# Score matmuls of two attention units issued in turns into two PSUM banks

**Profile.** One profiled execution on the slowest core, in us unless ns is written; L12 is line 12 of the kernel. 1 busy time (PEld: TensorE's weight loads), 2 busy tenths in 40 slices (PEclk: granted clock), 3 DMA queues, 4 the chain that ended last, 5 costly groups with the idle time before them and its releaser, 6 DMA issues.

```text
span 724.4 us, 12557 instructions
## 1 busy us (share of the span) xinstructions
PE 666.1 (92%) x4882; PEld 520.8 (72%) x4882; DVE 374.6 (52%) x925; ACT 335.0 (46%) x954; POOL 74.4 (10%) x177
## 2 busy tenths in 40 slices
PE   0897898999989999999899999999999999999995
PEld 0564685766856776677678779798788787888883
DVE  3577835477384555745645263473451644472333
ACT  1275832366354325644623345644535534643632
POOL 2100000000000000000003032002020023002001
PEclk9999998998995999889999999999999999999997
DMA  8600000000000000300100500000000000000000
GB/s 252 233 2 1 1 1 2 1 0 1 2 1 1 1 1 2 131 1 1 60 1 1 175 1 1 10 2 0 8 2 1 8 9 1 9 2 1 2 0 23
DMA packets 12983, 17.19 MB, mean 24 GB/s; under 512 B 1431, under 2 KB 10750, under 8 KB 12798
## 3 DMA queue, kind: packets, MB, share of 16 engines
q1 hardware_dynamic: 12382, 14.82, 6.2%
q10 hardware_dynamic: 544, 1.57, 0.6%
HBM read 15.35 MB, written 1.05 MB: 23 GB/s over the span
## 4 chain that ended last, share of the span: by engine, by line
PE 81%; DVE 10%; ACT 4%; issue 2%; POOL 1%; DMA 1%; SPq 1%; POOLq 0%; ACTq 0%; DVEq 0%
PE bank L938 26%; PE bank L1091 12%; PE bank L929 11%; PE bank L946 10%; PE bank L1100 6%; PE bank L970 5%; PE bank L958 4%; PE bank L1001 3%; DVE pT_lo L706 1%; PE bank L972 1%; PE bank L960 1%; ACT pr L512 1%; DVE mx L700 1%; PE bank L963 1%; PE bank L1006 1%
## 5 line engine op out<-in xcount | busy, mean ns | idle before, releaser
L938 PE MATMUL bank<-w_ring,g 128*128 128x256 f32 (+1 forms) x544 | 153.0, 432 | 2.5 <-ACT g L481 1.5
L938 PEld LDWEIGHTS bank<-w_ring,g 128*128 128x128 f32 x544 | 103.2, 196 | 39.1 <-issue 27.4
L512 ACT ACTIVATE pr<-bank,mx 128x128 f32<-128x128 f32 x384 | 109.2, 381 | 36.6 <-DVE mx L700 36.3
L481 ACT ACTIVATE g<-bank 128x256 f32<-128x256 f32 (+2 forms) x136 | 56.3, 428 | 129.0 <-PE bank L929 55.8
L706 DVE TENSOR_TENSOR pT_lo<-bank,pT_hi 128x512 f16<-128x512 f32 x96 | 65.7, 686 | 52.3 <-ACT pT_hi L506 51.5
L1091 PE MATMUL bank<-g,w_ring 128*128 128x128 f32 x768 | 88.9, 276 | 1.1 <-ACT g L522 0.8
L1091 PEld LDWEIGHTS bank<-g,w_ring 128*128 128x128 f32 x768 | 87.3, 192 | 3.4 <-issue 3.3
L700 DVE TENSOR_REDUCE mx<-bank 128x4 f32<-128x512 f32 x96 | 65.0, 685 | 29.9 <-PE bank L972 19.0
L929 PE MATMUL bank<-cst,g 128*128 128x128 f32 (+1 forms) x344 | 60.3, 289 | 21.8 <-DVE g L748 8.9
L443 POOL TENSOR_SCALAR vare<-var 128x1 f32<-128x1 f32 x56 | 11.8, 210 | 583.8 <-ACT g L496 479.5
L506 ACT CAST pT_hi<-bank 128x512 f16<-128x512 f32 x96 | 57.4, 604 | 23.3 <-PE bank L929 22.8
(11 more groups left out here) (129 smaller groups left out, 872.6 us busy)
## 6 DMA issues: line engine op xcount, KB each, us to landing
w_ring<-in_L_xattn_W SPq DMA_DIRECT2D x2, 1024.0 KB, 9.6
x<-in_x SPq DMA_DIRECT2D x8, 128.0 KB, 4.5
w_ring<-in_L_xattn_W_gate SPq DMA_DIRECT2D x2, 512.0 KB, 4.4
w_ring<-in_L_xattn_Wkv SPq DMA_DIRECT2D x1, 1024.0 KB, 6.9
w_ring<-in_L_xattn_Wq SPq DMA_DIRECT2D x1, 1024.0 KB, 4.8
w_ring<-in_L_xattn_Wo SPq DMA_DIRECT2D x1, 1024.0 KB, 5.7
out<-x SPq DMA_DIRECT2D x8, 128.0 KB, 1.7
w_ring<-in_L_xattn_v_qkv ACTq DMA_DIRECT2D x1, 768.0 KB, 4.5
```

The costliest lines, as they stand in the source:

```text
L481: nc.scalar.activation(to, of(b), func, **kw).then_inc(gone(w, name), 1)
L512: i = nc.scalar.activation(m.pr[:, n % 2, h * P:(h + 1) * P], b[:, h * P:(h + 1) * P], exp, bias=m.mx[:, n % 3, h:h + 1])
L938: i = mm(b[:, 0:width], stationary, moving, start=k == 0, stop=k == len(pairs) - 1)
```

**Old kernel.**

| what | value |
|---|---|
| time, median of three (lowest, highest) | 732.15 us (722.95, 733.27) |
| time of the profiled execution | 726.3 us |
| its span in the profile | 724.4 us |
| TensorE matmuls busy | 666.1 us (92%), 4882 records |
| TensorE weight loads busy | 520.8 us (72%) |
| VectorE / ScalarE / GpSimd busy | 374.6 (52%) / 335.0 (46%) / 74.4 us (10%) |
| self scores, L958: matmuls busy, records | 41.8 us, 128 |
| media scores, L970: matmuls busy, records | 36.9 us, 256 |

**Computes.**

```python
def sdpa(q, k, v, causal):
    scale = 1.0 / np.sqrt(q.shape[-1])
    scores = jnp.einsum('bhqd,bhkd->bhqk', q * scale, k)
    if causal:
        mask = jnp.tril(jnp.ones((q.shape[-2], k.shape[-2]), dtype=bool))
        scores = jnp.where(mask, scores, jnp.finfo(jnp.float32).min)
    p = jax.nn.softmax(scores.astype(jnp.float32), axis=-1).astype(q.dtype)
    return jnp.einsum('bhqk,bhkd->bhqd', p, v)
...
sim = jnp.einsum('bhid,bhjd->bhij', q, k)
neg_inf = jnp.finfo(sim.dtype).min
sim = jnp.where(media_mask[:, None, None, :], sim, neg_inf)
attn = jax.nn.softmax(sim, axis=-1)
out = jnp.einsum('bhij,bhjd->bhid', attn, v)
```

**Patch.** For self and media attention the step S of an even unit now fills the score banks of that unit and of the next, and issues their matmuls in turns: one into the first bank, one into the second. The masks of both follow, and with each the signal of its bank. The step S of an odd unit issues nothing on TensorE; ScalarE and VectorE still take the units one by one. ORDER is another string, found for these steps; its 4,000 characters are left out.

```diff
+PAIRED = ("self", "media")
...
     def stage(s, n):
+        if s == "S" and a in PAIRED:
+            return step(f"{a}.S{n}", [f"{a}.score.{n + k}" for k in range(2) if n % 2 == 0], [f"{a}.score.{n}"])
         if s == "S":
             return step(f"{a}.S{n}", [f"{a}.score.{n}"])
...
             def score(w, a, n):
                 name, m = f"{a}.score.{n}", slots[w.slot]
-                b = fill(w, name, *(OPERANDS[a] if n == 0 else ()))
-                if a == "self":
-
-                    r = slice(32 * n, 32 * n + 32)
-                    for g in range(2):
-                        mm(b[:, g * 2 * P:(g + 1) * 2 * P], m.qT[r, g, :], m.keo[r, g].rearrange("p e t -> p (e t)"),
-                           start=g == 0, stop=False, skip_group_check=True)
-                    i = mm(b[:, :], identb[:], causal[:].unsqueeze(1).broadcast_to([P, 4, P]), start=False, stop=True,
-                           skip_group_check=True)
-                elif a == "cross":
+                if a == "cross":
+                    b = fill(w, name, *(OPERANDS[a] if n == 0 else ()))
                     i = mm(b[:, :], cqT[w.row % 2][:, n, :].bitcast(F32R),
                            ckm[w.row % 2][:, n].rearrange("p h t -> p (h t)").bitcast(F32R), start=True, stop=True)
+                    done(w, i, name)
+                    return
+                if n % 2:
+                    return
+
+                banks = [fill(w, f"{a}.score.{u}", *(OPERANDS[a] if u == 0 else ())) for u in (n, n + 1)]
+                if a == "self":
+                    for g in range(2):
+                        for u, b in zip((n, n + 1), banks):
+                            r = slice(32 * u, 32 * u + 32)
+                            mm(b[:, g * 2 * P:(g + 1) * 2 * P], m.qT[r, g, :], m.keo[r, g].rearrange("p e t -> p (e t)"),
+                               start=g == 0, stop=False, skip_group_check=True)
                 else:
-
-                    r = slice(64 * (n % 2), 64 * (n % 2) + 64)
                     for h in range(4):
-                        c = n // 2 * 4 + h
-                        mm(b[:, h * P:(h + 1) * P], m.qT2[r, c, :], m.kT2[r, c, :], start=h == 0, stop=False,
-                           skip_group_check=True)
-                    i = mm(b[:, :], onesb[0:1, :], mrow[:, w.row, :].unsqueeze(1).broadcast_to([1, 4, T]), start=False,
-                           stop=True, skip_group_check=True)
-                done(w, i, name)
+                        for u, b in enumerate(banks):
+                            r, c = slice(64 * u, 64 * u + 64), n // 2 * 4 + h
+                            mm(b[:, h * P:(h + 1) * P], m.qT2[r, c, :], m.kT2[r, c, :], start=h == 0, stop=False,
+                               skip_group_check=True)
+                for u, b in zip((n, n + 1), banks):
+                    if a == "self":
+                        i = mm(b[:, :], identb[:], causal[:].unsqueeze(1).broadcast_to([P, 4, P]), start=False, stop=True,
+                               skip_group_check=True)
+                    else:
+                        i = mm(b[:, :], onesb[0:1, :], mrow[:, w.row, :].unsqueeze(1).broadcast_to([1, 4, T]), start=False,
+                               stop=True, skip_group_check=True)
+                    done(w, i, f"{a}.score.{u}")
```

More of the change, by code:

```diff
@@ L129 @@
 ROPE_TABLE = step("rope.table", ["rope"])
[L132 to L156, removed]
@@ new lines @@
+ORDER = ("CAa1B1ba0Aaa00A0ABa0Ab1B0A0Ba2cAa01A1bbBc1b0B1abBbb1ABa2Cc0a1BAcb21cC0C0a0AA0aaA2Ab2bBaa10a02AAC0CAA0cABaa0a"
+         "01BA11A0ba020bAAaBA1a0aBC1a0aa1A0ABb0bbABca112BB1Ab0BaA0abbB0Abab0BAba12101aBb1A0aCA0aBbAb100ABB1baaB1b0A100"
+         "BA1c2a2a0B0baBAC0AbcAcba1BaCA0acA1AA2aaB2ACCb1aaA0000AABbccC2aaC1ba010A2B0cAaACa001c2c2b22CaCCBA2ccC0a1AB10c"
+         "bbABCc00accC212ABcAb2C1cCcBAaabD0C2b12a3CBB23dCd11CDBcBb1dBb2b31DbcB22C3cdc33DDbDd1cb2CBb1BbC3DdbB2B3C11c1bD"
+         "2dB1B1CbdB32D2cbccbdBCC13d1B2CbD2c21cCCdccD3232c2BCDC3bdC23dc3C2CD2Cc2CC3cCcDCDdcccd1122Bb2Bbc1d3DBcEb2C2C24"
+         "Dc3e34e4DdDECEc3e3DeD2dCC2cd4DdcE44deE2ECD4de4Edde24E3E2cCeeD434c3DC23eeEcCCcF24dcfF4E3ffEf4DeedE555FFEef35D"
+         "33dDdEee5E5dF3Fd4D5DF434Dfd43dEEEfef44DE33deDd354ee3eE44E4eDDedd3F3eEDD5eE34DeEF45dEdd3D4f34f3f543DdFDDd5eFE"
+         "EdeFf5D5fFeE4Ddd3dD33E4eDdF3dd3DdE3eDFD43DEffd5f355DF3dD4F4e5Fe5e5Ed3ffEf45DFdEe5FF44f33FfeDdE4fF554ffD3DdEd"
+         "F5FDf3ee5e64GFd56gGg6EEFEfeE4f44EeGe5E4Fe4Eeg6f5Feg6efe4EGgEE6G45G4F56gFE6e4eGEffG5g4f6EF5eEf4E4F56fee4ge6E5"
+         "54FGgFfg4GgGE5E6f4Fe6GEEeFe5gHfg5Hff4eFhGF56G7h7hh55FFg5gfg7Hf6GFfF6Gff67H7667GHGghGfgFfg6H7FhHhGg575H6Gh7Fg"
+         "gHgG66gG5G57g65hF7h66GG6fHfg5gGFF7G75ghGFgH666gHfGf6F57fhh7GggH6f5HGhh77Ff5FH6gG7hH6HHHg5F77HhHH6hhGHhhf5H6G"
+         "67h7hHgghFGG7Gf65g6h7Fgg776HGh7f7GhH7Hh5Fh7H666ggGGHfGg76G2Hhghg6G76gCgghgHgG2G7G6676G6hcHG676g7GCGhHHgcg2hh"
+         "76GCgH7Hh76cC6c2h6GgGHGggh6c7GH2H7C07H0AghhA2Ha7Aa0Hhca7h72c0hHHCA0A7HhhCha7hHHA70ca2a70HAh70a7HhHChcah7AaH2"
+         "00CAAa00a7AH00AhA7Haah0aC7A7cHa0HhcAh7haHA101A0BBBA1b1aabbBbC00Ca122a2BA0AAa0Ba1b0b0bAcbAa100aaBA1A1A00A1A0A"
+         "aa11aABBab0B0B0A0AaaAaa0Aab2C0ca1bbABcBB0aA02B2cC1ca02C0ACAaa20A2a1bCA0Aa0Cb2bbc1cacA2Cc00B1a0B1aAA2bAA0BbaC"
+         "1ab0aAC0ABbB1220acAcCC1a1B0A1bbaBCcBB00ac1AcaCAbAabA2212b0C0a3B2Dcdc3d1CDBc3d3DCD2B2b1b2C23BDDcc1bd1dB3bdbd1"
+         "d2BC1B213bcB2CCcD1bCBb1B21b31bbCBcD11BDdcD2CcCc3b3B1b2Bb223cDbCB1BdbbD31CBcc1B1dCBb21BCb3c1dBDddbc23B2Cc1bCd"
+         "DC2b31d3Bc1D22dbDBCC33CdcD1B2Db2cbcCc321dCBd21bcc21DDBC1B31bCB3c2C2cB2b4DcCC4b2dEEec3eC34dDeE5D453E3cfe4Fdde"
+         "fF3d5E4D3fD3DDFEeFd4535FedfedD3EDd5ffDfDFd4DE344Ed3e3DE54eE33Fd4dfeE4dD4edED553eFdDeEfFFFEe3f3de4e5534DDf5Ed"
+         "efdFdD4E4Ed34D5eEe4E4Ee544eFEE4334feFDD4D5fff45eFdefEE4EFeEE3e45fFde53E3Fd5e4D4DefdeE43fFE5EFDed4dDdE55343F5"
+         "e4EDfeE3E4fF5Fe55ef4df35dDfFFFD3f3Ff55FeD3e44EEEedf43E5dDD6eFfFdeF46Dfe4dEGGgEE6gG6g4gG6Gef44EeFE6GFgE4ge455"
+         "e5eE4gFgE655f4Geef6e4fEfF5fG6FGEe4E4E445e7gFEf7EF6GefHefgG6hHh7fhH6H7Fh7h555FHg667G5gHGhG6Fh7hggfHGg5fF7HF77"
+         "75Hh7HHhhh6HG76f6HGhh7ghgG7h5Hfg5Fh6Ff7HHgh5G7g5G6f6fFFG657fgHgF666GHGGg766gF5g7Gh6hGg6HGg7fg7HH6GG7hGfh7g66"
+         "6GggGHGgH6hhH7G6hH77ggG7HH6gfh57ghHH66GFhHhgg65hgF7hghH7H5H7G7h7hGHhgf76gHH7hG77G7FHh66hhH7FGGG66HgHG7g65Gg7"
+         "fh6h6GghHHG77g5HhH67H77GhhHh6H7ghFHhgG6G76h6HGfh7gH7gHgH667hhGGgg77HhHhG")
```

**Forecast.** TensorE was taken to bound the kernel, at 81% of the last-ending chain. Self 14 us plus media 6.5 us gave 20.5, of which 17 us counted; 732 - 17 + 1 gave 716 us, between 699 and 734 us.

**Outcome.** The edit saved 6.4% of the run time.

The changed kernel takes 681.8 us (681.24 to 683.43, four runs) where the kernel before took 728.7 us beside it (722.95 to 733.27): a ratio of 0.9364, with a 95% interval of 0.9282 to 0.9445. Where some executions of a kernel took over 1.5% longer than its fastest, at a lower granted clock, medians and ratios are of its other executions.

What follows compares the result with a forecast made beforehand.

Steps and rivals of the forecast that it cites:

- the weight loads: In the score matmuls of paired units, loads were taken to remain one after the other, starts about 0.11 us apart.
- self scores: Self attention: two units go from 2.12 to about 1.2 us, 0.9 us for each of 16 pairs, 14 us in all.
- media scores: Media attention: a pair goes from 2.16 to 1.76 us, 0.4 us for each of 16 pairs, 6.5 us.
- share that reaches the end: About 81% of the 20.5 us saved in both attentions lies on the chain that ended last: 17 us.
- later maximum of a pair's first unit: First unit's mask comes after both units' matmuls and two banks are held together; charged 1 us net.
- the load floor: Media attention: sixteen weight loads at 0.11 us each set a minimum of 1.76 us for a pair.
- The worst case named: No overlap; first units of 32 pairs reach softmax 1.07 us later, half of 34 us exposed as TensorE wait: 749 us.
- this doubt: What the new order of steps does on its own, named beside whether partial-height fp32 matmuls overlap; no size given.

Runs made afterwards that it cites:

- the sequential form: Changed kernel with all matmuls of a pair's first unit issued before the second's, both masks still at the end; 690.14 us, ratio 0.9493 to before.
- blocks of two matmuls: Changed kernel with media units alternating two heads at a time, and self masks issued ahead, first unit's signal between the units; 685.17 us, one run.

**Why the prediction was wrong.**

The forecast was 716 us, between 699 and 734 us, at about even odds for a gain of over 2%. The kernel takes 681.8 us, 46.9 us less than before, where 16 us less was forecast. The direction was right, and so was the idea that matmuls of different partition groups run partly at the same time; what limits them was wrong, and the gain came out nearly three times as large.

**The main cause of the gain is that the matmuls of the two units now run at the same time, and it is nearly the whole gain.** With the order of steps, the pairing of steps and the early hold on two banks all kept, but the first unit's mask put back between the two units, the kernel took 723.8 us against 725.4 us of the kernel before, and at full clock each unit took 1.06 to 1.09 us again. With the second unit reading the first one's partitions, two banks and turns kept, it took 722.3 us, and pairs took 1.89 to 1.98 us at full clock in place of 1.06 to 1.12 us; four pairs at the lower clock took 3.0 to 3.7 us. So two things are needed: different partition groups, and no mask matmul between them. That the mask does it by its other rows (128 or 1, where the scores have 32 or 64), and not by its other type, is argued: at the same rows a change of type left the distance of two starts at 0.11 us, and a change of rows made it 0.20 us. Alternating the bank alone is not enough.

**The step that failed: the weight loads were taken to remain one after the other.** The forecast measured the distance of their starts, 0.11 us, and made 16 x 0.11 = 1.76 us the floor of a media pair. In the changed kernel sixteen loads take 1.00 us, and (1.00 - 0.188) / 15 = 0.054 us lie between two starts: the loads of different partition groups overlap as the matmuls do. Before, both units' loads were never side by side, so the 0.11 us said nothing of them. The Trainium skill's page "TensorE: Matmul & The Clock Gate", section "The mechanism" of its Part 3, says that a weight load overlaps running matmuls only when the row groups differ. For different groups the trace agrees (sixteen loads in 1.00 us beside their matmuls), and it shows loads over each other too. The "only" isn't borne out: in the kernel before, eight loads of one group took 0.96 us from the same start as that group's matmuls, which took 1.16 us.

**The terms, as forecast and as measured.** Scores are counted from the first score matmul to the mask, masks from their start to the next matmul or to their end, summed over the traces:

| term | forecast | measured |
|---|---|---|
| self scores | 14 us | 39.7 - 17.1 = 22.6 us |
| media scores | 6.5 us | 34.8 - 17.5 = 17.3 us |
| masks | 0 | 19.1 - 16.3 = 2.8 us |
| share that reaches the end | 81% | 42.8 of 42.7 us |
| later maximum of a pair's first unit | +1 us | no loss seen |

- Self attention: 0.9 us for each pair was forecast, 1.05 us came at full clock, 16 x 1.05 = 16.8 us. The other 5.8 us are units that ran at the lower clock before: six of the 32 took 2.00 us and one 1.21 us in place of 1.06 us, none did after.
- Media attention: 0.4 us for each pair was forecast, 1.07 us came. This is the load floor that wasn't there.
- The share of 81% was the share of TensorE in the chain before. Here it was no factor for work taken out of the engine that bounds: the forecast cut 20.5 to 17 us by it, and in fact the span fell by as much as the score and mask stretches did, with other small gains and 4.8 us of new TensorE waits about cancelling. What comes through depends on the order: with the overlap in the old order TensorE was busy for 40.6 us less than before, and the span fell by only 15.4 us.
- The clock was no term. Its mean was 0.96 before and 0.98 after in the profiled runs; as a share of the span the shortfall is 29 and 14 us. It goes with the overlap, but not with it alone: 0.949 to 0.967 in the runs of the kernel before beside the sequential form, 0.961 to 0.979 with the mask between the units, 0.979 to 0.989 with it moved behind both, but 0.969 to 0.976 with the overlap in the old order. At the same granted clock of 0.979, one run with the mask between the units and one with it moved took 714.9 and 694.0 us; so about 21 of the 33.7 us between the two kernels show without a difference in clock, as far as two single runs tell. Why the clock falls is not settled by this.
- The worst case named, every first unit reaching its softmax 1.07 us later, had no ground left once pairs took the time of one unit: the first unit's mask comes at 1.07 or 1.10 us, as before.

**The new order of steps gives nothing alone and is still needed.** Without overlap it stands at 723.8 us, as the kernel before (725.4 us). With overlap, the old string gave 711.0 us and the new one 681.8 us. In the old order TensorE idles for 83.5 of 709.0 us, in the new for 63.1 of 681.6 us. The forecast named this doubt but had no price for it. The 711 us belong to a string that was not found for paired steps, so they say what a fitting order is worth here, not what is the best for the old one.

**Issuing in turns is the smaller part.** With the units one after the other, without a mask between, the kernel already took 690.1 us. Turns add 8.3 us, which media attention accounts for, where a unit has eight records (pairs of 1.64 us against 1.10 us). With turns in self attention alone, self pairs kept 1.07 us, as without turns.

**What to carry to other kernels.**

Where small-K matmuls of independent work lie in different partition groups, put them next to each other in TensorE's stream, into different banks, and move a matmul over other rows (here the mask) out from between them; fine turns mattered here for units of eight records and not for units of four. Count both the loads and the matmuls as halved for two groups that overlap. Time taken out of the engine that bounds comes through whole only if the order of the steps behind it fits: here TensorE waited 20 us more in the old order than in the new one.

**What the runs showed of the hardware.**

- Two partition groups overlap in fp32 at full effect: eight 32x256 records in 1.07 us against 1.06 us for four, sixteen 64x128 records in 1.10 us against 1.08 us for eight.
- The overlap reaches over several records in the stream: four records of one group followed by four of the other took 1.07 us (whole overlap), eight followed by eight 1.64 us (half), and blocks of four 1.17 to 1.20 us.
- One mask matmul between them ends it: the causal mask over 128 rows for self attention, the mask over 1 row for media attention. The Trainium skill's page "TensorEngine Tiling (Array Packing)", section "Key Properties", says that a change of the tiling mode drains TensorE while different tiles run independently; the 1.06 us of each unit with the mask between, and 1.07 us for both without, agree, and so does the 0.09 us that a change of rows adds between two starts. The trace doesn't name the mode of a matmul. For media attention the signal that comes with the mask was not separated from it; in self attention a signal alone between the units left 1.08 us.
- The granted clock can fall to half with TensorE busy throughout. In the kernel before, this timeline and these windows (engine busy and count, then granted clock, DMA share, GB/s) show it right behind two media units:

```profile
509.40 1.16 PE L970 MATMUL bank<-g 64*128 64x128 f32 x8
510.49 0.39 PE L972 MATMUL bank<-mrow,onesb 1*128 1x512 bf16 x1
510.81 1.16 PE L970 MATMUL bank<-g 64*128 64x128 f32 x8
511.89 0.38 PE L972 MATMUL bank<-mrow,onesb 1*128 1x512 bf16 x1
512.21 1.06 PE L946 MATMUL bank<-encT,w_ring 128*128 128x128 f32 x4
```

```profile
508.00:512.00 4.00, 4.00 (x25) 2.96 (x23) 1.54 (x3) 1.42 (x6) 0.48 (x2) 1.00 0.00 0
512.00:516.00 4.00, 4.00 (x17) 3.36 (x16) 1.51 (x3) 2.52 (x11) 0.27 (x1) 0.57 0.12 37
```

  TensorE was busy for all of the 8 us, at 1.00 and then at 0.57 of the clock, that is at 2.4 and then mostly at 1.2 GHz. Over the media stage the clock was at its lower level for 3.4 us here, for 20.5 us with both units in one partition group and for 23.9 us with the mask between the units; in the five traces with overlap (the changed kernel, no turns in one or both attentions, the old order, blocks of two matmuls) it was never lower there. That few-row matmuls without overlap bring it about fits these traces and was not tested by itself.
- Two groups writing one bank at the same time were not tried.
